# Half of the top layer's products of x: from between the softmax parts to the waits of the tail

## What was changed

`top_x(2)` and `top_x(3)` are taken out of the attention, and the ring no longer has their two weight units. The second half of x and the two weight blocks are loaded once more, past the ring, into tiles that the interference has finished with: x into a half of `sums_mid`, the weights into `a_sum` and `a_im`. Their 32 products, of 128 columns each and already turned, go to bank 4 in seven lots in the tail. Four lots (2, 11, 9, 2) stand where `keep_clock` stood with 2, 10, 8, 3 products; three lots (3, 3, 2) stand where there was nothing.

```diff
-INT = TX + 4
+INT = TX + 2
...
+        x_home = sums_mid[:, 0:1, :]
+        top_homes = (a_sum, a_im)
...
             if u < INT:
-                return [(S["top_x_done"], 4 if u == XT else u - TX + 1)]
+                return [(S["top_x_done"], 2 if u == XT else u - TX + 1)]
...
+            def load_x_again():
+                sp.wait_ge(S["products_done"], N)
+                sp.dma_start(x_home.rearrange("p k c -> p (k c)"), x_in[:, KT // 2:KT, :].rearrange("p k b -> p (k b)"))\
+                  .then_inc(S["x_again_loaded"], 16)
...
+            def load_top(m):
+
+                sp.wait_ge(S["products_done"], FOUR_FROM)
+                sp.dma_start(top_homes[m].rearrange("p k c -> p (k c)"), w_plain[2 + m]).then_inc(top_loaded[m], 16)
...
+                if u == MEAS + 1:
+                    load_x_again()
+                if u in (POST, TOPZ):
+                    load_top(u - POST)
...
             def tx_out():
-                act.wait_ge(S["top_x_done"], 4)
+                act.wait_ge(S["top_x_done"], 2)
...
+            def top_x_turned(count):
+
+                x = x_home.rearrange("p k c -> p (k c)").rearrange("p (k b) -> p k b", k=KT // 2)
+                for _ in range(count):
+                    at, mt = divmod(next(x_product), DT)
+                    m, i = divmod(at, 4)
+                    if at == mt == 0:
+                        pe.wait_ge(S["x_again_loaded"], 16)
+                        pe.wait_ge(S["ri_ready"], 2 * N - 1)
+                    if i == mt == 0:
+                        pe.wait_ge(top_loaded[m], 16)
+                    pe.matmul(bank(4)[:, mt * P:(mt + 1) * P], top_homes[m][:, i, mt * P:(mt + 1) * P], x[:, at, :],
+                              start=at == mt == 0, stop=False)
...
             attend(3)
-            top_x(2)
             attend(4)
             attend(5)
-            top_x(3)
             project_out(0, (0, 1))
...
             sum_and_turn_sup(1)
+            top_x_turned(3)
             measure(0, 0)
             weigh(1, 1)
             weigh(1, 2)
             measure(0, 1, (0,))
+            top_x_turned(3)
             weigh(1, 3)
             measure(0, 1, (1,))
+            top_x_turned(2)
             turn_sup(0)
-            keep_clock(2)
+            top_x_turned(2)
             measure(1, 0, (0,))
             turn_sup(1)
             measure(1, 0, (1,))
             measure(1, 1)
             w = plain(POST)
-            keep_clock(10)
+            top_x_turned(11)
             pe.wait_ge(S["amp_ready"], 1)
...
-            keep_clock(8)
+            top_x_turned(9)
             pe.wait_ge(S["z2_ready"], 1)
             transposes(bank(3), td, "z2_turned")
             w = plain(TOPZ)
-            keep_clock(3)
+            top_x_turned(2)
```

More of the change, by code:

```diff
@@ L15 @@
 from contextlib import ExitStack
+from itertools import count
 import concourse.bass as bass
@@ L131, in build_program @@
     w_split = dram("w_split", [SPLIT - QK + 1, P, UNIT])
-    w_plain = dram("w_plain", [UNITS - TX, P, UNIT])
+    w_plain = dram("w_plain", [UNITS - TX + 2, P, UNIT])
     enc_bias = dram("enc_bias", [4, UNIT])
@@ L153, in unit_source @@
             return x_in.rearrange("p k b -> p (k b)")
-        return w_plain[u - TX]
+        return w_plain[u - TX + (2 if u >= INT else 0)]
     with ExitStack() as ctx:
@@ L265, in build_program @@
             bias_hi_ready bias_lo_ready g_done var_ready std_ready norm_made z_ready z_turned gelu_made
-            h_hi_ready h_lo_ready top_x_done x1_copied
+            h_hi_ready h_lo_ready top_x_done x1_copied x_again_loaded
             s_copied s_turned s_hi_ready s_lo_ready
@@ L274, in build_program @@
         S = {name: sem("s_" + name) for name in names}
+        top_loaded = [sem(f"top_loaded{i}") for i in range(2)]
         def loaded(u):
@@ L1018, in _ @@
         def _(pe):
+            x_product = count()
             def transposes(dst, src, name):
@@ L1149, in top_x @@
                 for i in parts:
-                    mm = pe.matmul(bank(0), x[:, 4 * m + i, :], w[:, i, :], start=m + i == 0, stop=m + i == 6)
+                    mm = pe.matmul(bank(0), x[:, 4 * m + i, :], w[:, i, :], start=m + i == 0, stop=m + i == 4)
                 if 3 in parts:
                     mm.then_inc(S["top_x_done"], 1)
+            def top_x_turned(count):
[10 more added lines that the diff above has]
+                              start=at == mt == 0, stop=False)
             def project_out(part, kts, mts=range(DT)):
@@ L1374, in _ @@
             for mt in range(DT):
-                pe.matmul(bank(4)[:, mt * P:(mt + 1) * P], x1[:, mt * P:(mt + 1) * P], ident[:, :], start=mt == 0, stop=False)
-            keep_clock(8)
+                pe.matmul(bank(4)[:, mt * P:(mt + 1) * P], x1[:, mt * P:(mt + 1) * P], ident[:, :], start=False, stop=False)
+            top_x_turned(9)
             pe.wait_ge(S["z2_ready"], 1)
```

## What the kernel has to compute

```python
sr, si = enc_r(x), enc_i(x)                 # 2 layers of 2048, norm and gelu between
q, k, v (r and i) = products with Wq, Wk, Wv
w = softmax(|q k*| * HD ** -0.5)            # 4 tokens, 8 heads
attn_r, attn_i = (w @ v) @ Wo               # real and imaginary part
R, I = attn_r, attn_i times int_Wr, int_Wi  # "interfere"
f = cos(phase between tokens) * strength
sup = sum(f * R), sum(f * I); norm
amp = |sup @ meas_M|
z = gelu(layernorm(amp @ post_W + post_b))
h = relu(concat([z, r_x]) @ W_top1 + b_top1)   # r_x: 2048 of the 2560 inputs
h = relu(h @ W_top2 + b_top2); y = h @ W_top3
```

## Where the time went without the edit

| | |
|---|---|
| median of 3 runs | 446.05 us (444.6 to 446.69) |
| the profiled execution | 446.59 us; span of its slowest core 444.8 us |
| TensorE busy | 418.9 us (94%) |
| VectorE, ScalarE busy | 294.0 us (66%), 280.2 us (63%) |
| share of the chain that ended last | PE 69%, DMA 17%, DVE 7%, ACT 5% |
| granted TensorE clock after the first 11 us | 0.9 or more of full speed |

### One profiled run, no edit

The page is one execution under the profiler, slowest core; times in us unless marked ns, Lnnn a source line. Parts: engine busy times, 40 slices in busy tenths (PEclk is TensorE's granted clock), DMA queues, the critical chain, the costliest instruction groups (busy, mean ns, idle before and its releaser), DMA issues.

```text
span 444.8 us, 5254 instructions; the slowest of 8 cores (439.7 to 444.8 us)
## 1 busy us (share of the span) xinstructions
PE 418.9 (94%) x2030; PEld 333.3 (75%) x2030; DVE 294.0 (66%) x409; ACT 280.2 (63%) x409; POOL 24.3 (5%) x29
## 2 busy tenths in 40 slices
PE   0969999989999899999999999999999999999997
PEld 0748768766788667888778887876577788888886
DVE  1668878868897688794755544545733658869721
ACT  3467766999778997775768687866543453222223
POOL 2400000000000000000000000000000024232000
PEclk9969999999999999999999999999999999999999
DMA  7999999999999999999696213200068055510000
GB/s 205 306 343 346 347 351 344 347 323 337 344 337 339 332 336 338 343 345 344 233 303 245 104 59 131 92 4 0 1 202 292 3 192 195 183 49 0 1 2 0
DMA packets 13587, 95.60 MB, mean 215 GB/s; under 512 B 1685, under 2 KB 1702, under 8 KB 2166
## 3 DMA queue, kind: packets, MB, share of 16 engines
q1 hardware_dynamic: 13258, 94.94, 62.8%
q0 software_dynamic: 304, 0.33, 0.4%
HBM read 95.26 MB, written 0.00 MB: 214 GB/s over the span
## 4 chain that ended last, share of the span: by engine, by line
PE 69%; DMA 17%; DVE 7%; ACT 5%; issue 2%; SPq 0%; ACTq 0%; DVEq 0%
PE high_banks L1035 15%; PE low_banks L1035 10%; DMA raw<-w1r 10%; PE low_banks L1088 8%; PE high_banks L1193 7%; DMA raw<-w1i 7%; PE low_banks L1075 5%; PE high_banks L1100 3%; PE low_banks L1150 3%; DVE w_lo L709 3%; PE high_banks L1169 3%; PE low_banks L1169 3%; PE low_banks L1126 2%; PE low_banks L1269 2%; ACT w_hi L407 2%
## 5 line engine op out<-in xcount | busy, mean ns | idle before, releaser
L709 DVE TENSOR_TENSOR w_lo<-raw,w_hi 128x1024 fp32r<-128x1024 f32 x144 | 169.7, 1220 | 65.4 <-ACT w_hi L407 64.8
L407 ACT CAST w_hi<-raw 128x1024 fp32r<-128x1024 f32 x144 | 143.7, 1048 | 44.5 <-DMA raw<-w1r 19.2
L1035 PE MATMUL low_banks<-w_hi,hs 128*128 128x512 f32 x128 | 42.1, 398 | 1.9 <-DVE w_lo L709 1.9
L1035 PE MATMUL low_banks<-w_hi,x_hi 128*128 128x512 f32 x64 | 27.9, 437 | 16.2 <-DVE w_lo L709 16.1
L1035 PE MATMUL high_banks<-w_hi,hs 128*128 128x512 f32 x128 | 41.9, 396 | 0.0
L1088 PE MATMUL low_banks<-hs,w_hi 128*128 128x512 f32 x128 | 40.0, 394 | 0.0
L1035 PEld LDWEIGHTS low_banks<-w_hi,hs 128*128 128x128 f32 x128 | 24.0, 188 | 9.0 <-DVE w_lo L709 3.1
L1035 PEld LDWEIGHTS low_banks<-w_hi,x_hi 128*128 128x128 f32 x64 | 13.1, 205 | 21.9 <-issue 13.3
L1035 PEld LDWEIGHTS high_banks<-w_hi,hs 128*128 128x128 f32 x128 | 24.0, 188 | 6.2 <-issue 1.5
L1035 PE MATMUL high_banks<-w_hi,x_hi 128*128 128x512 f32 x64 | 26.1, 408 | 1.9 <-DVE w_lo L709 1.7
L1088 PEld LDWEIGHTS low_banks<-hs,w_hi 128*128 128x128 f32 x128 | 23.8, 188 | 4.9
(11 more groups left out here) (207 smaller groups left out, 734.6 us busy)
## 6 DMA issues: line engine op xcount, KB each, us to landing
raw<-w1r SPq DMA_DIRECT2D x16, 1024.0 KB, 15.2
raw<-w1i SPq DMA_DIRECT2D x16, 1024.0 KB, 15.0
raw<-w2r SPq DMA_DIRECT2D x16, 1024.0 KB, 14.7
raw<-w2i SPq DMA_DIRECT2D x16, 1024.0 KB, 14.9
raw<-w_plain SPq DMA_DIRECT2D x16, 1024.0 KB, 5.0
raw<-w_split SPq DMA_DIRECT2D x8, 1024.0 KB, 11.2
raw<-x SPq DMA_DIRECT2D x1, 1024.0 KB, 10.5
z<-x SPq DMA_DIRECT2D x1, 768.0 KB, 17.1
```

What stands on the lines that cost most here:

```text
L407: act.copy(words(h)[0], unit_raw(u)[:, half * HALF:(half + 1) * HALF]).then_inc(S["w_hi_ready"], 1)
L709: dve.tensor_tensor(lo, unit_raw(u)[:, half * HALF:(half + 1) * HALF], hi, ALU.subtract)\
L1035: mm = pe.matmul(bank(4 * e + c), x[a_][:, k, :], w[b_][:, chunk * 512:(chunk + 1) * 512], start=k + j == 0, stop=k == KT - 1 and j == 2)
```

## Expected

The prediction took TensorE to bound the kernel before and after the change. From 446.05 us it took off 7.0 us for the attention and added 0.6 us for the tail, giving 439.6 us, range 438.2 to 441.8.

## Timing with the edit

The edit saved 1.5% of the run time.

| | before | after |
|---|---|---|
| undisturbed runs | 444.6 to 446.69 us, median 445.69 | 438.97 and 438.75 us |
| ratio | | 0.9847, interval 0.9806 to 0.9889 |
| span of the slowest core | 444.8 us | 437.2 us |
| third to fourth (last) spreading of weights | 20.38 us | 13.65 us |
| last spreading to TensorE's last product | 113.13 us | 113.19 us |

The kernel became 1.5% faster; 0.0153 x 445.69 is 6.8 us (4.9 to 8.6 by the interval). In some runs, among them two more of the changed kernel (452.28 and 451.86 us), the cores of one die or of both had a lower granted clock, so the whole times compared in this document are those of undisturbed runs, in which every core kept 0.99 or more of the full clock, and the stretches are those of cores that did.

What follows compares the result with a forecast made beforehand.

Steps and rivals of the forecast that it cites:

- All of it lies on the path: Attention between the softmax parts: both groups' 7.26 us on TensorE count fully, as long as nothing else is waiting there.
- That wait was foreseen, at 0.2 us: Attention: attend(5) waits some 0.2 us for VectorE's correction of the third attend output, ready at 316.21 us.
- The gain of the stretch, 7.0 us: Attention: taking out two groups of 3.63 us each, less some 0.2 us of wait, gains about 7.0 us.
- The tail's cost, 0.6 us: Tail: eight products in three lots overhang their waits by 0.25, 0.18 and 0.11 us; 0.6 us entered the sum.
- the 0.24 us given for the replaced clock-keeping products: Tail: 24 products take the places of 23 clock-keeping ones, costing nothing, at most 0.24 us.
- The loads: x and two weight blocks, asked for over 15 us ahead of use while the queue is mostly idle: no wait.
- The strongest way to the other side: Softmax chain limits, 7.26 us become waits; tail pays 1.92 us and waits for weights: about 448.3 us; chance of slower 0.02.

## Review

### Why the total was right and two of its terms were not

**The main cause.** The kernel became 6.8 us faster (ratio 0.9847, 0.9806 to 0.9889) because two groups of top-layer products (`top_x(2)` and `top_x(3)`) left a stretch that TensorE bounds. Between the third and the fourth spreading of the softmax weights the time fell from 20.38 to 13.65 us, 6.73 us; from there to the last product it rose from 113.13 to 113.19 us, at a granted clock of 1.00 in both kernels. With the groups left out of the kernel altogether and the tail as it was, the first stretch was 13.66 us; with the tail's products alone it stayed at 20.38; with the weight ring as before and one small product in place of each group it was 13.93. So the gain is the groups' own time on TensorE; the tail took back 0.06 us of it, and the earlier loads have no part in it that the stretches show.

**"All of it lies on the path": right.** The prediction held that the groups, once put there as filling, had become the length of the stretch. TensorE was busy for 20.38 us of the 20.38 us of that stretch, so a filling there was no filling. One could see it before the change: the work behind each group began where the group ended, with no bracket of idle time. After the change TensorE waits once, 0.29 us, for VectorE's correction of the third attend output, which `attend(5)` needs. That wait was foreseen, at 0.2 us.

**The gain of the stretch, 7.0 us: a little too large.** It was 6.73. Three more lines of the kernel before:
```profile
313.22 1.97 PE L1126 MATMUL low_banks<-w_first,v_sb 128*64 128x128 f32 x32
...
323.78 1.03 PE L1169 MATMUL high_banks<-o_t,w_hi 128*128 128x512 f32 x2
...
329.77 0.27 PE L1112 MATMUL low_banks<-w_rows,mask 128*32 128x32 f32 x8
```
I priced both groups at 3.63 us, the distance from a group's start to the next instruction group's start. That holds for the first (315.12 to 318.75). Behind the second, whose next start was 323.78 after 320.65, the records overlap: from the group's start to the last spreading there were 329.77 - 320.65 = 9.12 us, and without the group the same products take 322.15 - 316.48 = 5.67, so it was worth 3.45. The pair of attends took 2.36 us (314.12 to 316.48) in place of 1.90 (318.75 to 320.65), 0.46 us that came back, and the pair ahead of it 0.11 us less (312.33 to 314.12 in place of 313.22 to 315.12): 3.63 + 3.45 - 0.46 + 0.11 = 6.73.

**The tail's cost, 0.6 us: mis-sized by a factor of ten.** It was 0.06 us. The step that failed was to hold the recorded durations of the three lots of 3, 3 and 2 products that stand ahead of waits (0.72, 0.72 and 0.48 us) against the idle times of those waits in brackets (0.47, 0.54 and 0.37 us), which left about 0.5 us (0.54 by the terms); the rest of the 0.6 was not worked out, only bounded by the 0.24 us given for the replaced clock-keeping products. A product's record runs on past the time at which the next may start: eight products in a row are recorded with 1.95 us, yet the next work starts 1.78 us after them (401.84 to 403.62 in the changed kernel). The end of such a record is modelled by the profile, so the starts are the part to go by. The work around the waits in the kernel before:
```profile
400.53 1.99 PE L1238 MATMUL low_banks<-ident,prod 128*128 128x128 f32 x16
...
406.68 0.60 PE L1225 MATMUL low_banks<-pair_cos,diag 128*128 128x256 f32 x2
...
409.45 1.95 PE L1269 MATMUL low_banks<-sup_t,raw 128*128 128x128 f32 x16
...
412.48 0.59 PE L1227 MATMUL low_banks<-pair_cos,diag 128*128 128x256 f32 x2
...
414.64 1.95 PE L1269 MATMUL low_banks<-sup_t,raw 128*128 128x128 f32 x16
...
427.65 3.70 PE L1133 MATMUL low_banks<-raw,ta 128*128 128x512 f32 x8
```
By starts, a lot takes 0.67, 0.70 or 0.54 us of TensorE's order in the changed kernel, what is left of the wait included, and the waits had room for 0.63, 0.71 and 0.53 us, counted from where the work ahead of them lets go (409.45 + 1.78 = 411.23 for a wait that ended at 411.94; behind the work at 400.53 the next start is possible after 1.84 us, as 392.91 to 394.75 shows). Only the first lot overhangs, by 0.04 us, and the measuring behind it, which no longer starts behind a wait, makes that up: 3.64 us to the next start in place of 3.68. The Trainium skill's page "TensorE: Matmul & The Clock Gate", section "Step-by-step: what each phase is for", says that the drain of one matmul overlaps the start of the next and that a row of them is therefore closer than a single one's latency; the starts of this trace fit that, with 1.78 us against a recorded 1.95. Behind the three lots the turning starts 0.01 us later than before (87.19 against 87.18 us after the last spreading). The replaced clock-keeping products came out as expected: the lot of 11 lets the next product start 0.15 us later than the 10 did (98.03 against 97.88 us after the last spreading), and 0.06 us of that is left at the end.

**The loads: right.** The prediction expected no wait for x and the two weight blocks. The first weight block landed at 374.1 + 6.7 = 380.8 us, 14 us ahead of its first product.

**What the two misses did to the total.** They lay on opposite sides: 0.3 us of gain too much in the attention, 0.5 us of cost too much in the tail. That they partly cancelled was luck. 439.6 us was forecast, 438.97 and 438.75 measured; of what is left, 0.36 us is the starting point, as the prediction took 446.05 us for the kernel before, and with a fourth run its median is 445.69. The strongest way to the other side, that the softmax chain of VectorE and ScalarE becomes the limit, did not come: the wait of 0.29 us and what came with it took back 0.46 - 0.11 = 0.35 us in all. The 448.3 us given for that case held 0.3 us of waiting for weights that no row had shown, and no such wait came.

### What to carry to other kernels

Work that was put into waits must be looked at again when the waits are gone: if the engine's timeline has no idle time around it, and the work behind it has its inputs, its length is now the price, and here moving it into waits that other engines end was worth nearly all of it. It was so cheap because 24 of the 32 products took the places of 23 whose result nobody reads, and the other 8 found room in three waits. How much a wait can take is read from starts, the wait's end less the start of the work ahead plus that work's start-to-start time, and not from the bracket's idle time. Cutting the work into pieces mattered little here: with the eight added products in one lot in place of three the end came 0.06 us later than in the changed kernel. The Trainium skill's page "Perfetto Trace Analysis", section "Optimization Strategy", says that kernels whose limiting engine changes over time may gain from interleaving those stretches; here the stretch with the limit on TensorE gave up 6.73 us and the one with waits took the work for 0.06 us.

### What the runs showed of the hardware that I had not expected

TensorE's work right behind these waits started up more slowly than the same work without one: the first pair of weighing products took 0.54 us from start to start behind its wait (411.94 to 412.48), and 0.44 us where eight products ahead had made it late (402.56 to 403.00); the first measuring took 3.68 and 3.58 us. So each of the two waits cost some 0.1 us more than its idle time, and work that overran them got that back: of the 1.15 us by which the lot of eight delayed the first measuring, 0.16 were left at the third weighing and 0.12 at the end, against the kernel before (113.25 and 113.13 us). Why the start-up takes that time was not tried. A wait is not the only place where such a time shows: a pair of attends takes 1.79 us to the next start with another attend behind it (312.33 to 314.12), and 1.90 with a top-layer group behind it (313.22 to 315.12 before), with no bracket of idle time in either.

The stretches repeat closely over the cores at 0.99 or more of the clock, and between kernels that are alike in them: the first lies between 13.65 and 13.70 us in the changed kernel, in the one with the groups left out and in the one with the single lot, the second between 113.12 and 113.14 us in the kernel before and with the groups left out. Whole runs differ by 2 us and more; a difference of 0.06 us can be read in the stretches though no comparison of whole times would show it.
